# One sequence of maxima, the head blocks' subtraction on GpSimd, and value products two steps at a time

## The chip, the core and the metric

The kernel runs on one core of a Trainium2 chip. The metric is device time in microseconds (us) of one execution. Before the change the median of three runs is 3169.0 us (3166.71 to 3174.38).

## The reference, cut to what matters

```python
x = L0_attn_x                                  # (4, 2048, 256)
xn = layernorm(x)
x = x + attn(xn) + ffn(xn)

# attn: Q, K, V per token, 16 heads of 16; rope; softmax over the HEADS of one token
score = einsum('bsid,bsjd->bsij', Q, K) / sqrt(16)
out   = einsum('bsij,bsjd->bsid', softmax(score), V)

# ffn: h = rmsnorm(xn); latent attention over the sequence, then mixture of experts
c = h @ Wdkv; k = c @ Wuk; v = c @ Wuv; q = h @ Wq          # 16 heads of 16
scores = where(causal, q k^T / sqrt(16), -1e9)              # 2048 x 2048, per batch and head
y = xn + (softmax(scores) @ v) @ Wo
y = y + moe(rmsnorm(y))                                     # 8 experts, top 2
```

Two attentions matter here. The causal one over 2048 tokens is done for 4 x 16 heads. The one over the heads of a token (head blocks) is done for all 8192 tokens and is small and elementwise.

## The kernel before, in words

The kernel has stages that end in a barrier: projections (to about 458 us), attention (`phase2_attend`, to about 2086 us), then routing and experts. The change is in `phase2_attend` alone.

A **unit** is four heads of one batch, 16 units in all (`UNITS`). A unit has 40 **steps** (`STEPS`): for each of four chunks of 512 queries, the tiles of 128 keys up to the diagonal, 4, 8, 12 and 16 of them. The last four tiles of a chunk are diagonal and have 512, 384, 256 and 128 live queries. In a step TensorE makes scores in two halves (`scores`, L1094 on, L1109), each into its own two-bank tile `st_ps[u]`; ScalarE turns each half into probabilities (`exps`, L1030 on, L1036); TensorE multiplies them by the values into `pv_ps` (`values`, L1118 on, L1127, fp32, four tiles of 32 columns side by side). `scores` of step i waits until the exponential of step i - 1 has read the same half. `values` runs `LAG` = 2 steps behind, and there are `LAG + 1` probability buffers.

The softmax of a row needs its maximum before its scores can be made, for the negated maximum enters the scores as two more rows of the product. So while unit n is worked off, the scores of unit n + 1 are made a first time, with queries as rows, only to be reduced. This is cut in 72 **pairs** (`PAIRS`, `N_PAIR`), each of two ring banks (items). `score_pair` (L1078) fills two of the three banks of `ring_ps`; VectorE reduces each item (`reduce_item`, L971) and frees its bank. A pair waits for `ring_free` up to the first item of the pair before it. 60 pairs have items of 512 columns (one head, or 2 x 256); 12 are shorter.

`PAIRS_BY` says how many pairs are out after each step. It spreads the 72 pairs over the first 35 steps of the unit, two in most steps, three in some, and none in the last five (`AHEAD`). In a step TensorE issues scores, half of the step's pairs, the value products of step i - 2, and the rest of the pairs. After the last pair VectorE reduces the pieces to one negated maximum per row (`reduce_maxima`, L978), TensorE transposes it at step 36 (L1092), VectorE splits it in two bf16 rows (L986, L988), and SP stores these beside the next unit's queries.

GpSimd works on the head blocks, two a unit: products and sums for the scores (`score_heads`, L890 to L898), later the weighted values (`weigh_heads`, L905 to L927), and once a unit a quotient (`divide`, L938). Between them VectorE takes the maximum (L998) and subtracts it (L1000), at steps 12 and 20 of its own order (`SHIFT_AT`), and ScalarE takes the exponential (L1043) two steps later. SP loads the unit after next, stores sums and values, and follows `pv_done`.

Of the kernel before, what the change touches and what calls it, by code (L numbers as in the profile page):

```python
# [665 lines left out]
def phase2_attend(nc, apart, qk_heads, v_units, o, head_qkv, attn_rows, first_units):  # L666
# [17 lines left out]
    LAG = 2  # L684

    AHEAD = 5
    skipped = lambda c, kt: max(0, kt - TT * c) * P
    step_cost = [CT + CT - skipped(c, kt) for c, kt in STEPS[:N_STEP - AHEAD]]
    pair_cost = [P + 2 * heads * width for _, heads, (_, _, width) in PAIRS]
    PAIRS_BY = [sum(sum(pair_cost[:m + 1]) * sum(step_cost) <= sum(step_cost[:i + 1]) * sum(pair_cost)  # L690
                    for m in range(N_PAIR)) for i in range(N_STEP)]
    assert PAIRS_BY[N_STEP - AHEAD - 1] == N_PAIR

    with ExitStack() as ctx:
# [14 lines left out]
        piece_max = sb("p2_piece_max", [P, HG, KT, NC])  # L709
# [48 lines left out]
        SHIFT_AT = (12, 20)  # L758
# [7 lines left out]
        N_ITEM = 2 * N_PAIR + 1  # L766
        assert SLOTS * N_ITEM % RING == 0

        MAX_ITEM = N_ITEM - 1

        def ring_item(n, s, r):

            return N_ITEM * n + r, (N_ITEM * s + r) % RING

        def units(eng, body):

            for n in range(UNITS):
                body(n, n % SLOTS, (n - 1) // SLOTS, (n - 1) % SLOTS, n + 1 < UNITS)

        def first(n):  # L780
            return isinstance(n, int) and n == 0

        def next_round(j, k):

            return j + (k + 2) // SLOTS

        @block.sync
        def _(sp):
            def store_neg_rows(n, s):
                wait_apart(sp, ring_free, RING + ring_item(n - 1, 0, MAX_ITEM)[0] + 1, apart)  # L790
                store_neg(sp, q6[s], neg_hi, neg_lo, neg_stored)
# [63 lines left out]
        def _(pool):  # L855
# [7 lines left out]
            nc.gpsimd.memset(piece_max[:, :, :, :], -3e38).then_inc(consts, 1)  # L863
# [23 lines left out]
            def score_heads(m, u, loads, before):  # L887

                wait_apart(pool, head_loaded[u], 16 * loads, apart)
                step(nc.gpsimd.tensor_tensor(  # L890
                    terms[:, :, :, :], head_in[:, u, 0, :, :].unsqueeze(2).to_broadcast([P, H, H, DH]),
                    head_in[:, u, 1, :, :].unsqueeze(1).to_broadcast([P, H, H, DH]), ALU.mult), before + 1)
                width = DH // 2
                for k in range(STEPS_A - 1):
                    step(nc.gpsimd.tensor_tensor(terms[:, :, :, 0:width], terms[:, :, :, 0:width],  # L895
                                                 terms[:, :, :, width:2 * width], ALU.add), before + 2 + k)
                    width //= 2
                nc.gpsimd.tensor_tensor(head_s[:, u, :, :], terms[:, :, :, 0], terms[:, :, :, 1], ALU.add  # L898
                                        ).then_inc(head_scored, 1)
                wait_apart(pool, head_scored, m + 1, apart)  # L900

# [38 lines left out]
            def body(n):  # L940
                for u in range(2):
                    weigh_heads(2 * n + u, u, n, steps(2 * n + 2, 2 * n + u))
                    load_heads(2 * n + 2 + u, u)

                for u in range(2):
                    score_heads(2 * n + 2 + u, u, n + 2, steps(2 * n + 2 + u, 2 * n + 2))

            body(0)
            with pool.Fori(1, UNITS - 1) as n:
                body(n)  # L950
                divide(n - 1)
            for u in range(2):
                weigh_heads(2 * (UNITS - 1) + u, u, UNITS - 1, steps(2 * UNITS, 2 * (UNITS - 1) + u))
# [5 lines left out]
        def _(dve):  # L959
# [7 lines left out]
            def reduce_item(m, half, g, bank):  # L967
                h, heads, (i, pc, width) = PAIRS[m]
                h += half * PAIR
                dve.wait_ge(ring_filled, g + 1)  # L970
                nc.vector.tensor_reduce(piece_max[:, h:h + heads, i, pc],  # L971
                                        ring_ps[bank][:, 0:heads * width].rearrange("p (h k) -> p h k", h=heads), AX_X,
                                        ALU.max).then_inc(ring_free, 1)

            def reduce_maxima(n, last_item):

                dve.wait_ge(ring_free, RING + last_item + 1)
                nc.vector.tensor_reduce(neg_max[:, 0:HG * KT], piece_max[:, :, :, :].rearrange("p h i c -> p (h i) c"), AX_X, ALU.max, negate=True  # L978
                                        ).then_inc(neg_max_done, 1)

            def split_maxima(n, g, bank):

                dve.wait_ge(ring_filled, g + 1)

                dve.wait_ge(neg_stored, 64 * n)
                nc.vector.tensor_copy(neg_hi[:, :], ring_ps[bank][0:HG * KT, 0:P]).then_inc(neg_hi_done, 1)  # L986
                dve.wait_ge(neg_hi_done, n + 1)
                nc.vector.tensor_tensor(neg_lo[:, :], ring_ps[bank][0:HG * KT, 0:P], neg_hi[:, :], ALU.subtract  # L988
                                        ).then_inc(ring_free, 1)
# [5 lines left out]
            def shift_heads(m, u):  # L995
# [8 lines left out]
            def body(n, s, j, k, has_next):  # L1004
                done = 0
                for i in range(N_STEP):
                    if i in SHIFT_AT:
                        u = SHIFT_AT.index(i)
                        shift_heads(2 * n + u, u)
                    if i == INVERSE_AT and not first(n):  # L1010
                        invert_sums(n - 1)
                    upto = PAIRS_BY[i] if has_next else 0
                    for m in range(done, upto):
                        for half in range(2):
                            reduce_item(m, half, *ring_item(n, s, 2 * m + half))
                    if done < upto == N_PAIR:
                        reduce_maxima(n + 1, ring_item(n, s, MAX_ITEM - 1)[0])
                    done = upto
                    if has_next and i == N_STEP - AHEAD + 1:
                        split_maxima(n + 1, *ring_item(n, s, MAX_ITEM))  # L1020
            units(dve, body)

        @block.scalar
        def _(act):
# [26 lines left out]
            def body(n, s, j, k, has_next):  # L1051
                for i in range(N_STEP):
                    if i - 2 in SHIFT_AT:
                        u = SHIFT_AT.index(i - 2)
# [7 lines left out]
            units(act, body)  # L1062

        @block.tensor
        def _(pe):
            def score_pair(s, m, rnd, g, bank):

                h, heads, (i, pc, width) = PAIRS[m]
                banks = [ring_ps[(bank + half) % RING] for half in range(2)]
                if m == 0:  # L1070
                    pe.wait_ge(loaded[s], N_LOAD * (rnd + 1))
# [17 lines left out]
            def transpose_max(n, g, bank):  # L1089
                pe.wait_ge(neg_max_done, n + 1)  # L1090
                pe.wait_ge(ring_free, g + 1)
                nc.tensor.transpose(ring_ps[bank][:, 0:P], neg_max[:, :], ident[:, :]).then_inc(ring_filled, 1)  # L1092
# [41 lines left out]
            def body(n, s, j, k, has_next):  # L1134
                def maxima(first, end):

                    for m in range(first, end):
                        score_pair((s + 1) % SLOTS, m, next_round(j, k), *ring_item(n, s, 2 * m))

                done = 0  # L1140
                for i in range(N_STEP):
                    scores(n, s, i, 0)
                    scores(n, s, i, 1)
                    upto = PAIRS_BY[i] if has_next else 0
# [5 lines left out]
                    done = upto  # L1150
                    if has_next and i == N_STEP - AHEAD + 1:
                        transpose_max(n + 1, *ring_item(n, s, MAX_ITEM))
                for i in range(N_STEP - LAG, N_STEP):
                    values(n, s, i)
            units(pe, body)
# [909 lines left out]
```

## Time and profile before

| | before |
|---|---|
| median of three runs | 3169.0 us |
| the profiled execution | 3161.69 us |
| its span in the trace | 3160.2 us |
| TensorE busy (matmuls) | 2568.8 us, 81% |
| VectorE busy | 2379.8 us, 75% |
| GpSimd busy | 2236.2 us, 71% |
| ScalarE busy | 1543.0 us, 49% |
| attention stage | 461 to 2086 us |

Shares are averages over stages that have different limits. The profile's slices show TensorE, VectorE and GpSimd all at eight to nine tenths from about 460 to 1990 us, which is the attention stage up to its last unit; the last unit has no maxima to make. In the rows below a line such as L971 is a line of the kernel before, "idle" or a bracket behind a row is the time that the engine stood still before it and what ended that, and PEld is TensorE's loading of weights.

### The profile page before, as it was taken

The numbers are of one execution on the slowest core, as the hardware profiler recorded it, in microseconds if no ns is written. First come the engines' busy times: TensorE is split into PE (matmuls) and PEld (weight loads), VectorE is DVE, ScalarE is ACT, GpSimd is POOL, SyncE is SP. The second block draws the span as 40 slices with busy tenths as digits, with TensorE's granted clock in tenths as the row PEclk, the third lists the DMA queues.
The fourth block names the chain that finished last, engine by engine and source line by source line (L and its number), as shares of the span: only waits on it lengthen the run. The fifth ranks groups of instructions, "written<-read, shape, count | busy, mean of one in ns | idle before, by whom it ended". The sixth has DMA issues, their size and how long they took to land. (4 is left out here: it accounts for less than half of the span.)

```text
span 3160.2 us, 60322 instructions
## 1 busy us (share of the span) xinstructions
PE 2568.8 (81%) x21392; PEld 1318.1 (42%) x21392; DVE 2379.8 (75%) x3812; ACT 1543.0 (49%) x2314; POOL 2236.2 (71%) x1193
## 2 busy tenths in 40 slices
PE   7969978899989998899989998948749888999600
PEld 4534432333233333333233333217638777777500
DVE  4447759888988889888988889305657999999334
ACT  2222216666666666667666666822214444444200
POOL 4433339889888988888888988946746656666376
PEclk9979989999999999999999999977759999999855
DMA  6996542232322233222322220147756666666686
GB/s 195 201 299 200 171 145 63 51 75 80 85 72 62 77 83 78 56 81 79 82 62 75 80 81 24 33 140 245 237 192 220 208 201 201 207 211 206 210 248 203
DMA packets 346974, 435.68 MB, mean 138 GB/s; under 512 B 40859, under 2 KB 276861, under 8 KB 346749
## 3 DMA queue, kind: packets, MB, share of 16 engines
q1 hardware_dynamic: 300796, 350.81, 38.5%
q0 software_dynamic: 17920, 54.55, 5.4%
q10 hardware_dynamic: 28032, 27.27, 2.5%
q8 instruction: 147, 2.41, 0.3%
q14 instruction: 79, 0.64, 0.1%
HBM read 273.43 MB, written 158.47 MB: 137 GB/s over the span
## 5 line engine op out<-in xcount | busy, mean ns | idle before, releaser
L971 DVE TENSOR_REDUCE p_piece_max<-p_ring 128x1 f32<-128x512 f32 (+3 forms) x2160 | 1279.4, 653 | 163.2 <-PE p_ring L144 110.7
L1036 ACT ACTIVATE p_probs<-p_st 128x1024 f32<-128x1024 f32 (+3 forms) x1280 | 1076.7, 894 | 497.6 <-PE p_st L1109 295.6
L1109 PE MATMUL p_st<-unit_q,unit_k 64*128 64x512 bf16 (+3 forms) x3520 | 419.1, 348 | 16.5 <-POOL p_minus_one L869 11.5
L905 POOL TENSOR_TENSOR p_terms<-p_head_p,p_head_in 128x4096 f32<-128x4096 f32 x32 | 347.4, 10856 | 102.0 <-ACT p_head_p L1043 101.7
L1127 PE MATMUL p_pv<-p_probs,unit_vg 128*32 128x512 f32 (+3 forms) x3520 | 409.9, 542 | 0.0
L1739 POOL TENSOR_TENSOR p_pv<-p_pr,p_qkv 128x4096 f32<-128x4096 f32 x32 | 347.4, 10857 | 37.0 <-ACT p_pr L1837 36.4
L1078 PE MATMUL p_ring<-unit_k,unit_q 64*128 64x512 bf16 (+3 forms) x1600 | 273.1, 355 | 101.2 <-DVE p_piece_max L971 100.0
L1910 PE MATMUL p_y_ps<-p_w,p_hid 128*128 128x256 f32 x1152 | 284.1, 403 | 27.6 <-ACT p_hid L1850 27.5
L890 POOL TENSOR_TENSOR p_terms<-p_head_in 128x4096 f32<-128x4096 f32 x32 | 283.0, 8844 | 7.6 <-POOL p_head_s L898 4.4
L1897 PE MATMUL p_hid_ps<-p_rT,p_w 128*128 128x256 f32 x1152 | 263.4, 382 | 3.3 <-issue 2.2
L911 POOL TENSOR_TENSOR p_terms<-p_terms 128x2048 f32<-128x2048 f32 (+2 forms) x96 | 252.7, 2632 | 17.1 <-POOL p_terms L911 11.4
L895 POOL TENSOR_TENSOR p_terms<-p_terms 128x2048 f32<-128x2048 f32 (+2 forms) x96 | 252.0, 2625 | 17.1 <-POOL p_terms L895 11.4
L1910 PEld LDWEIGHTS p_y_ps<-p_w,p_hid 128*128 128x128 f32 x1152 | 227.6, 203 | 66.7 <-ACT p_hid L1850 34.3
L1078 PEld LDWEIGHTS p_ring<-unit_k,unit_q 64*128 64x128 bf16 x1600 | 70.8, 93 | 432.9 <-DVE p_piece_max L971 427.0
L1897 PEld LDWEIGHTS p_hid_ps<-p_rT,p_w 128*128 128x128 f32 x1152 | 219.9, 192 | 35.9 <-issue 5.5
L1109 PEld LDWEIGHTS p_st<-unit_q,unit_k 64*128 64x128 bf16 x3520 | 139.7, 95 | 197.3 <-ACT p_probs L1036 92.2
L1109 PE MATMUL p_st<-p_q,p_k 34*128 34x512 bf16 (+7 forms) x1600 | 188.2, 346 | 0.0
L1127 PE MATMUL p_pv<-p_probs,p_vg 128*32 128x512 f32 (+3 forms) x1600 | 186.3, 542 | 0.0
L1969 POOL DMA_INDIRECT p_ye<-expert_rows,p_pos x128 | 132.6, 1036 | 72.2 <-issue 71.9
L1078 PE MATMUL p_ring<-p_k,p_q 64*128 64x512 bf16 (+3 forms) x800 | 135.6, 352 | 49.7 <-DVE p_piece_max L971 49.1
L1775 DVE TENSOR_TENSOR p_prod<-p_q_ps,p_qkv 128x4096 f32<-128x4096 f32 x32 | 141.5, 4421 | 32.1 <-ACT p_q_ps L1830 32.1
L1384 POOL DMA_INDIRECT sorted_rows<-p_th,p_pos x128 | 134.0, 1047 | 37.5 <-issue 36.3
(194 smaller groups left out, 3603.8 us busy)
## 6 DMA issues: line engine op xcount, KB each, us to landing
p_w<-ffn_w SPq DMA_DIRECT2D x144, 512.0 KB, 5.1
qk_parts<-p_parts SPq DMA_DIRECT2D x64, 384.0 KB, 3.2
head_qkv<-p_heads SPq DMA_DIRECT2D x16, 1536.0 KB, 6.7
p_rows<-sorted_rows SPq DMA_DIRECT2D x72, 256.0 KB, 4.2
expert_rows<-p_y ACTq DMA_DIRECT2D x72, 256.0 KB, 5.6
unit_q<-qk_parts SPq DMA_DIRECT2D x132, 128.0 KB, 3.2
unit_k<-qk_parts SPq DMA_DIRECT2D x132, 128.0 KB, 3.6
p_x<-attn_x SPq DMA_DIRECT2D x32, 512.0 KB, 5.7
```

The lines of the kernel that those rows point to most:

```text
L890: step(nc.gpsimd.tensor_tensor(terms[:, :, :, :], head_in[:, u, 0, :, :].unsqueeze(2).to_broadcast([P, H, H, DH]), head_in[:, u, 1, :, :]. ...
L895: step(nc.gpsimd.tensor_tensor(terms[:, :, :, 0:width], terms[:, :, :, 0:width], terms[:, :, :, width:2 * width], ALU.add), before + 2 + k)
L905: step(nc.gpsimd.tensor_tensor(terms[:, :, :, :], head_p[:, u, :, :].unsqueeze(2).to_broadcast([P, H, DH, H]), head_in[:, u, 2, :, :].rear ...
L911: step(nc.gpsimd.tensor_tensor(terms[:, :, :, 0:width], terms[:, :, :, 0:width], terms[:, :, :, width:2 * width], ALU.add), before + 2 + k)
L971: nc.vector.tensor_reduce(piece_max[:, h:h + heads, i, pc], ring_ps[bank][:, 0:heads * width].rearrange("p (h k) -> p h k", h=heads), AX_X ...
L1036: nc.scalar.activation(probs[:, 2 * turn_of(s, i) + u, :, 0:width], st_ps[u][:, :, 0:width], ACT.Exp).then_inc(probs_done, 1)
L1078: last[half] = nc.tensor.matmul(banks[half][:, k * width:(k + 1) * width], q6[s][rows, h + k, i * P:(i + 1) * P], k6[s][rows, h + k, pc * ...
L1109: last = nc.tensor.matmul(st_ps[u][:, half, 0:width], k6[s][rows, PAIR * second + u, kt * P:(kt + 1) * P], q6[s][rows, PAIR * second + u, ...
L1127: last = nc.tensor.matmul(pv_ps[hh * VW:(hh + 1) * VW, skip:CT], vg[s][:, kt, hh * VW:(hh + 1) * VW], probs[:, 2 * turn_of(s, i) + hh % PA ...
L1739: nc.gpsimd.tensor_tensor(pv[:, u, :, :, :], pr[:, u, :, :].unsqueeze(2).to_broadcast([P, H, DH, H]), qkv[:, u, 2, :].rearrange("p (j d) - ...
L1897: last = nc.tensor.matmul(hid_ps[i][:, f * ROW_TILE:(f + 1) * ROW_TILE], w1[:, u, k, (2 * i + f) * P:(2 * i + f + 1) * P], rT[:, k, :], st ...
L1910: last = nc.tensor.matmul(y_ps[t][:, 0:D], hid[:, f, t * P:(t + 1) * P], w2[:, u, f, :], start=f == 0, stop=f == FB - 1)
```

## The change

Three things change in `phase2_attend`.

1. The pairs of all units form one sequence. The function `issued(n, i)` gives how many pairs of the whole kernel are out after step i of unit n. Pairs go on at the same rate through the end of a unit: the last six steps (`AHEAD` = 6) already make the first ten pairs of the unit after next. In unit 0 its 72 pairs are spread over 34 steps and ten more follow. The negation comes after the first pair of the next sequence and the transposition after the third. `piece_max` gets a second buffer, and items of the ring are counted over the whole kernel (`pair_item`, `turn_item`).
2. The head blocks' subtraction goes from VectorE to GpSimd (`shift_heads`), behind the products of the next two blocks and ahead of both weightings. VectorE keeps the maxima, at steps 12 and 14 (`HEADS_AT`).
3. `LAG` becomes 3, with four double buffers of probabilities, and the value products run only in odd steps, those of steps i - 3 and i - 2 together; the last two steps' follow after the loop.

With the new counting, pairs per step of a steady unit are 2 2 1 1 2 2 2 2 2 2 1 0 2 2 3 2 2 2 2 2 2 2 1 0 2 2 2 2 2 3 2 2 2 2 2 2 2 2 1 1 (before: 2 2 2 1 3 2 2 2 3 1 2 1 3 2 2 2 2 3 2 2 2 2 1 2 2 2 2 2 3 2 2 2 2 2 3 0 0 0 0 0).

```diff
-    LAG = 2
-    AHEAD = 5
...
+    LAG = 3
+    AHEAD = 6
+    TOTAL = N_PAIR * (UNITS - 1)
+    diagonal_step = lambda c, kt: kt >= TT * c
+    step_cost = [CT + P // 4 - max(0, kt - TT * c) * P + P // 16 * diagonal_step(c, kt) for c, kt in STEPS]
+    pair_cost = [HALF + heads * width for _, heads, (_, _, width) in PAIRS]
+    STEPS_BY = [sum(step_cost[:i + 1]) / sum(step_cost) for i in range(N_STEP)]
+    PAIRS_BY = [sum(pair_cost[:m + 1]) / sum(pair_cost) for m in range(N_PAIR)]
+    END = STEPS_BY[N_STEP - AHEAD - 1]
+    def issued(n, i):
+        share = STEPS_BY[i]
+        work = share / END if n == 0 and share < END else n + 1 - END + share
+        whole = int(work + 1e-9)
+        return min(TOTAL, N_PAIR * whole + sum(by <= work - whole + 1e-9 for by in PAIRS_BY))
+    NEGATED_AT = [min(N_PAIR * u + 1, TOTAL) for u in range(1, UNITS)]
+    TURNED_AT = [min(N_PAIR * u + 3, TOTAL) for u in range(1, UNITS)]
...
-        SHIFT_AT = (12, 20)
+        HEADS_AT = (12, 14)
...
+            def shift_heads(m, u):
+                wait_apart(pool, head_max_done, m + 1, apart)
+                nc.gpsimd.tensor_tensor(head_s[:, u, :, :], head_s[:, u, :, :],
+                                        head_max[:, u, :].unsqueeze(2).to_broadcast([P, H, H]), ALU.subtract
+                                        ).then_inc(head_shifted, 1)
...
             def body(n):
                 for u in range(2):
+                    shift_heads(2 * n + u, u)
+                for u in range(2):
                     weigh_heads(2 * n + u, u, n, steps(2 * n + 2, 2 * n + u))
...
-                dve.wait_ge(head_max_done, m + 1)
-                nc.vector.tensor_tensor(head_s[:, u, :, :], head_s[:, u, :, :],
-                                        head_max[:, u, :].unsqueeze(2).to_broadcast([P, H, H]), ALU.subtract
-                                        ).then_inc(head_shifted, 1)
...
-                    upto = PAIRS_BY[i] if has_next else 0
+                    done, upto = before_step(n, i), ISSUED[n][i]
                     cut = done + (upto - done + 1) // 2
                     maxima(done, cut)
-                    if i >= LAG:
+                    if i >= LAG and i % 2:
                         values(n, s, i - LAG)
+                        values(n, s, i - LAG + 1)
                     maxima(cut, upto)
-                for i in range(N_STEP - LAG, N_STEP):
+                for i in range(N_STEP - LAG + 1, N_STEP):
                     values(n, s, i)
```

## Rows read from the trace of the kernel before

**Rows 1.** Timelines: the attention stage's first and last work.
```profile
461.16 1.04 PE L1109 MATMUL p_st<-unit_q,unit_k 64*128 64x512 bf16 x4 [11.51 <-POOL p_minus_one L869]
...
2078.03 0.58 ACT L1049 COPY p_pv_sb<-p_pv 128x512 f32<-128x512 f32 x1 [0.97 <-PE p_pv L1127]
...
2083.70 2.35 POOL L938 TENSOR_TENSOR p_raw<-p_raw,p_spread 128x1024 f32<-128x1024 f32 x1
```
**Rows 2.** Tile of the negated maxima: min/median/max ns, first and last start in us.
```profile
L978 DVE TENSOR_REDUCE p_neg_max<-p_piece_max x15: 419/420/422, 561.7 to 1990.4; 128x64 f32<-128x256 f32 x15
```
**Rows 3.** Windows, unit 5: length, busy (count) PE, PEld, DVE, ACT, POOL; clock, DMA.
```profile
977.70:1079.60 101.90, 91.95 (x1063) 32.33 (x1061) 89.11 (x152) 69.77 (x86) 87.62 (x38) 1.00 0.30 75
```
**Rows 4.** Waits of PE, DVE and POOL in unit 5: total us, times, longest us.
```profile
PE p_ring L1078 <- DVE p_piece_max L971: 9.8, 15, 1.5
...
DVE p_piece_max L971 <- PE p_ring L144: 6.8, 3, 6.2
DVE p_neg_hi L986 <- PE p_ring L1092: 2.7, 1, 2.7
DVE p_piece_max L971 <- PE p_ring L1078: 2.1, 7, 0.7
...
POOL p_terms L905 <- ACT p_head_p L1043: 6.8, 1, 6.8
```
**Rows 5.** Groups by form, DVE, unit 5: busy us, mean ns, idle us before, releaser.
```profile
L971 DVE TENSOR_REDUCE p_piece_max<-p_ring 128x1 f32<-128x512 f32 x112 | 69.7, 682 | 2.9 <-PE p_ring L1078 2.1
...
L1000 DVE TENSOR_TENSOR p_head_s<-p_head_s,p_head_max 128x256 f32<-128x256 f32 x2 | 1.9, 945 | 0.1
```
**Rows 6.** Timeline of PE, one full step: start us, us, instructions.
```profile
1046.94 0.39 PE L1078 MATMUL p_ring<-unit_k,unit_q 64*128 64x512 bf16 x2
1047.17 1.03 PE L1109 MATMUL p_st<-p_q,p_k 64*128 64x512 bf16 x8
1048.12 0.39 PE L1078 MATMUL p_ring<-unit_k,unit_q 64*128 64x512 bf16 x2
1048.43 1.07 PE L1127 MATMUL p_pv<-p_probs,p_vg 128*32 128x512 f32 x8
1049.43 0.39 PE L1078 MATMUL p_ring<-unit_k,unit_q 64*128 64x256 bf16 x4
...
1049.78 1.03 PE L1109 MATMUL p_st<-p_q,p_k 64*128 64x512 bf16 x8
```
**Rows 7.** Timeline of PE, two pairs side by side in a step of three.
```profile
1050.73 0.39 PE L1078 MATMUL p_ring<-unit_k,unit_q 64*128 64x512 bf16 x2
1051.92 0.39 PE L1078 MATMUL p_ring<-unit_k,unit_q 64*128 64x512 bf16 x2 [0.80 <-DVE p_piece_max L971]
```
**Rows 8.** Two lines over the whole span: min/median/max ns, first and last start.
```profile
L1000 DVE TENSOR_TENSOR p_head_s<-p_head_s,p_head_max x32: 424/1450/5604, 495.8 to 2026.6; 128x256 f32<-128x256 f32 x32
...
L924 POOL TENSOR_TENSOR p_head_o<-p_head_o,p_head_inv x32: 619/620/622, 530.4 to 2081.8; 128x256 f32<-128x256 f32 x32
```
**Rows 9.** Timeline of PE, value products of three steps in one block.
```profile
1078.13 1.50 PE L1127 MATMUL p_pv<-p_probs,p_vg 128*32 128x384 f32 x24
1079.57 0.39 PE L1109 MATMUL p_st<-unit_q,unit_k 64*128 64x512 bf16 x2
```
**Rows 10.** Timelines of ACT and PEld: exponentials, and a score that waits for one.
```profile
1046.22 1.02 ACT L1036 ACTIVATE p_probs<-p_st 128x1024 f32<-128x1024 f32 x1
1047.81 1.94 ACT L1036 ACTIVATE p_probs<-p_st 128x1024 f32<-128x1024 f32 x2 [0.57 <-PE p_st L1109]
...
2058.26 3.91 ACT L1036 ACTIVATE p_probs<-p_st 128x1024 f32<-128x1024 f32 x4 [0.27 <-PE p_st L1109]
...
2060.26 0.11 PEld L1109 LDWEIGHTS p_st<-unit_q,unit_k 64*128 64x128 bf16 x4 [0.56 <-ACT p_probs L1036]
```
**Rows 11.** Cores: the span and the mean granted clock.
```profile
core 0: 3160.2 us, clock 0.925
```
**Rows 12.** Timeline of POOL, end of the second head block's scores in unit 0.
```profile
502.00 0.62 POOL L898 TENSOR_TENSOR p_head_s<-p_terms 128x256 f32<-128x256 f32 x1 [0.18 <-POOL p_terms L895]
```

More of the change, by code:

```diff
@@ L683, in phase2_attend, with before_step @@
     RING = 3
-    LAG = 2
-    AHEAD = 5
[L687 to L692, printed above, removed]
+    LAG = 3
[12 more added lines that the diff above has]
+        return min(TOTAL, N_PAIR * whole + sum(by <= work - whole + 1e-9 for by in PAIRS_BY))
+    ISSUED = [[issued(n, i) for i in range(N_STEP)] for n in range(UNITS)]
+    assert all(ISSUED[n][N_STEP - AHEAD - 1] == N_PAIR * (n + 1) for n in range(UNITS - 1))
+    NEGATED_AT = [min(N_PAIR * u + 1, TOTAL) for u in range(1, UNITS)]
+    TURNED_AT = [min(N_PAIR * u + 3, TOTAL) for u in range(1, UNITS)]
+    def before_step(n, i):
+        return ISSUED[n][i - 1] if i else ISSUED[n - 1][N_STEP - 1] if n else 0
     with ExitStack() as ctx:
@@ L764, in phase2_attend, with pair_item, turn_item, units @@
         assert SLOTS * N_STEP % (LAG + 1) == 0
[L766 to L775, printed above, removed]
-            for n in range(UNITS):
[L778 to L785, printed above, removed]
+        def pair_item(p):
+            return 2 * p + sum(at <= p for at in TURNED_AT)
+        def turn_item(u):
+            return 2 * TURNED_AT[u - 1] + u - 1
+        def units(body):
+            for n in range(UNITS):
+                body(n, n % SLOTS)
         @block.sync
@@ L789, in store_neg_rows @@
             def store_neg_rows(n, s):
-                wait_apart(sp, ring_free, RING + ring_item(n - 1, 0, MAX_ITEM)[0] + 1, apart)
+                wait_apart(sp, ring_free, RING + turn_item(n) + 1, apart)
                 store_neg(sp, q6[s], neg_hi, neg_lo, neg_stored)
@@ L861, in _ @@
             nc.gpsimd.memset(neg_max[:, :], 0.0)
-            nc.gpsimd.memset(piece_max[:, :, :, :], -3e38).then_inc(consts, 1)
+            nc.gpsimd.memset(piece_max[:, :, :, :, :], -3e38).then_inc(consts, 1)
             wait_apart(pool, consts, 1, apart)
@@ L951, in _ @@
                 divide(n - 1)
+            for u in range(2):
+                shift_heads(2 * (UNITS - 1) + u, u)
             for u in range(2):
@@ L993, in invert_sums, with head_maxima, body @@
                 nc.vector.reciprocal(inverse[:, :], sums[:, :]).then_inc(inverse_steps, 1)
-            def shift_heads(m, u):
+            def head_maxima(m, u):
                 dve.wait_ge(head_scored, m + 1)
                 nc.vector.tensor_reduce(head_max[:, u, :], head_s[:, u, :, :], AX_X, ALU.max).then_inc(head_max_done, 1)
-                dve.wait_ge(head_max_done, m + 1)
-                nc.vector.tensor_tensor(head_s[:, u, :, :], head_s[:, u, :, :],
-                                        head_max[:, u, :].unsqueeze(2).to_broadcast([P, H, H]), ALU.subtract
-                                        ).then_inc(head_shifted, 1)
-            def body(n, s, j, k, has_next):
-                done = 0
+            def body(n, s):
                 for i in range(N_STEP):
[L1007 to L1010, printed above, removed]
+                    if i in HEADS_AT:
+                        u = HEADS_AT.index(i)
+                        head_maxima(2 * n + u, u)
+                    if i == INVERSE_AT and n:
                         invert_sums(n - 1)
-                    upto = PAIRS_BY[i] if has_next else 0
-                    for m in range(done, upto):
+                    for p in range(before_step(n, i), ISSUED[n][i]):
                         for half in range(2):
[L1015 to L1021, printed above, removed]
+                            reduce_item(p, half)
+                        if p + 1 in NEGATED_AT:
+                            reduce_maxima(1 + NEGATED_AT.index(p + 1))
+                        if p + 1 in TURNED_AT:
+                            split_maxima(1 + TURNED_AT.index(p + 1))
+            units(body)
         @block.scalar
@@ L1061, in body, with score_pair @@
                 copy_pv(n, NC - 1)
-            units(act, body)
+            units(body)
         @block.tensor
         def _(pe):
-            def score_pair(s, m, rnd, g, bank):
+            def score_pair(p):
+                n, m, g = 1 + p // N_PAIR, p % N_PAIR, pair_item(p)
+                s = n % SLOTS
                 h, heads, (i, pc, width) = PAIRS[m]
-                banks = [ring_ps[(bank + half) % RING] for half in range(2)]
+                banks = [ring_ps[(g + half) % RING] for half in range(2)]
                 if m == 0:
-                    pe.wait_ge(loaded[s], N_LOAD * (rnd + 1))
+                    pe.wait_ge(loaded[s], N_LOAD * (n // SLOTS + 1))
                 pe.wait_ge(ring_free, g + 2)
@@ L1087, in score_pair, with transpose_max @@
                     last[half].then_inc(ring_filled, 1)
-            def transpose_max(n, g, bank):
+            def transpose_max(n):
+                g = turn_item(n)
                 pe.wait_ge(neg_max_done, n + 1)
                 pe.wait_ge(ring_free, g + 1)
-                nc.tensor.transpose(ring_ps[bank][:, 0:P], neg_max[:, :], ident[:, :]).then_inc(ring_filled, 1)
+                nc.tensor.transpose(ring_ps[g % RING][:, 0:P], neg_max[:, :], ident[:, :]).then_inc(ring_filled, 1)
             def scores(n, s, i, u):
@@ L1132, in _, with maxima, body @@
             pe.wait_ge(consts, 2)
[L1134 to L1140, printed above, removed]
+            def maxima(first, end):
+                for p in range(first, end):
+                    score_pair(p)
+                    if p + 1 in TURNED_AT:
+                        transpose_max(1 + TURNED_AT.index(p + 1))
+            def body(n, s):
                 for i in range(N_STEP):
@@ L1143, in body @@
                     scores(n, s, i, 1)
[L1144 removed]
+                    done, upto = before_step(n, i), ISSUED[n][i]
                     cut = done + (upto - done + 1) // 2
                     maxima(done, cut)
[L1147 removed]
+                    if i >= LAG and i % 2:
                         values(n, s, i - LAG)
+                        values(n, s, i - LAG + 1)
                     maxima(cut, upto)
[L1150 to L1153 removed]
+                for i in range(N_STEP - LAG + 1, N_STEP):
                     values(n, s, i)
[L1155 removed]
+            units(body)
 ROW_TILE = 256
```

32 lines of the change are left out of this document (17 added, 15 removed).

## The prediction

> **What bounds the kernel now.** I read four views in this order: busy time by stage, waits by engine inside one unit, the costs of single operations, and the order of instructions on TensorE. The change touches the attention stage alone. It starts at 461.2 us and ends with GpSimd's last product, 2083.70 + 2.35 = 2086.1 us; ScalarE ends its last copy at 2078.6 us [rows 1]. From one unit's negated maxima to the next is (1990.4 - 561.7) / 14 = 102.05 us [rows 2], and in the stretch from the start of unit 5 to the start of unit 6 TensorE is busy 91.95, VectorE 89.11 and GpSimd 87.62 of 101.9 us [rows 3]. No engine is full, so the waits decide. VectorE waits 6.8 + 2.7 + 2.1 us for TensorE, TensorE 9.8 us for VectorE, GpSimd 6.8 us for ScalarE's head exponential [rows 4]. The two long waits of VectorE (6.2 and 2.7 us) are the last five steps of a unit, which carry no maxima. In the other 35 steps VectorE, TensorE and a ring of three banks hold each other: a score pair gives VectorE two reductions of 69.7 / 112 = 0.62 us [rows 5], about 0.60 in a long run. GpSimd's work is 101.9 - 6.8 = 95.1 us a unit.
>
> **The steady step before.** Scores take 0.95 us, a pair followed by value products 0.31, value products 1.00, a pair followed by scores 0.23 (0.35 with its masks): 2.49 us with two pairs [rows 6]. VectorE needs 4 x 0.60 = 2.40 for the same step. One is as full as the other, and the two pairs lie 1.3 and 1.2 us apart, which is what three banks want: a pair may be written when the first item of the pair before it has been reduced. Where two pairs stand side by side, the second waits: 1050.73 to 1051.92 us, 0.80 us idle [rows 7].
>
> **Part 1, maxima in one sequence.** The 72 pairs of a unit are spread over 40 steps, where 35 carried them, and the transposed maxima come three pairs late, so VectorE no longer sits through 6.2 + 2.7 us [rows 4]. That offers up to 8.9 us a unit. The transposition stays about five steps ahead of the next unit's first score, so the stores of the maxima are as well hidden as now. The second buffer of piece maxima costs one longer memset, nothing in the loop. Loads of a unit are issued by the middle of the unit two before it and its pairs start at step 34, so I add no wait. Unit 0 gets 82 pairs and unit 14 gets 62.
>
> **Part 2, subtraction to GpSimd.** VectorE loses two instructions, 1.9 us in this unit [rows 5]. Its durations run from 0.42 to 5.60 us with a median of 1.45 [rows 8], though the shape never changes, so something holds it. The Trainium skill (SBUF — State Buffer, Who interferes with whom) says that a VectorE instruction with two SBUF inputs contends with a GpSimd instruction that reads SBUF; the spread agrees, and by it the whole hold goes, which those 1.9 us already contain. GpSimd gains two of 0.62 us (nearest row: the same shape with the same broadcast, [rows 8]) and two gaps: 1.6 us, so 96.7 us a unit. Behind its new wait for the head maxima are queued the value products of the head blocks; VectorE makes those maxima at steps 12 and 14, ScalarE's exponential stood at step 14 before too, and GpSimd has slack as long as a unit takes over 96.7 us. Cost now: nothing. If all other waits went, this engine would be the bound, at about 97.
>
> **Part 3, value products of two steps together.** Call an even step and the odd one behind it a couple. Gain first. The last three steps' value products already stand in one block (384, 256 and 128 columns, 768 in all) and take 1.44 us to the next score [rows 9]; one full block of 512 takes 1.00 [rows 6]. So 256 columns are 0.44 us, and a block has 0.12 us besides its columns; the pair before a block costs 0.08 more than one before scores. Each of the 18 merges saves these 0.20 us, 3.6 us a unit on TensorE, and a double block of 1024 columns takes 1.88 us. The Trainium skill (TensorEngine Tiling (Array Packing), Key Properties) says that a change of tiling mode drains TensorE; by it merging pays, and these 0.20 us are the drain as the rows show it.
>
> Against it stand two waits that the value products covered.
> - ScalarE: an exponential starts 1047.81 - 1047.17 = 0.64 us after the first score of its step, the second 0.97 later, and each lasts 1.02 [rows 6, 10]. A score waits for the exponential that frees its bank: the one that began at 2058.26 + 0.97 ends at 2060.25, and the weights load at 2060.26 [rows 10]. So with the couple starting at 0, the odd step's second score can't start before 0.64 + 0.97 + 1.02 = 2.63 and ends at 3.10, where the work (0.95 + two pairs 0.46 + 0.95) would be done at 2.36.
> - The ring: the couple's pairs stand A, B (even step, side by side), C before the double block, D behind it. A pair's matmuls last 0.39 us [rows 7] before its first item is reduced, some 0.42 with the step between engines, and a freed bank is written 0.12 later (the pairs of [rows 7] are 1.19 apart). A starts at 0.95 and its items are reduced from 1.39 (after D's of the couple before) to 1.99 and 2.59; B starts at 2.11, its first item is done at 3.19, and C starts at 3.31. Then 0.31 to the values, 1.88 for the double block, D at 5.50, the next couple at 5.73, say 5.7. VectorE has B's second item and C's two, 1.8 us, to cover the 2.6 us from C to D's first item; it idles 0.9.
>
> A full couple so takes 5.7 us, where two steps took twice 2.49, or 2.61 with a masked pair as the one of [rows 6].
>
> **The sum for a unit.** Of 20 couples nine are full (9 x 5.70 = 51.3) and three are diagonal ones of widths 512 and 384 behind full values (3 x 5.75 = 17.3). Three full ones have small values behind them and go by VectorE, 3 x 4.8 = 14.4. The first has no values at all: 4.75. The narrow ones (256 and 128) take 3.55, 3.55, and 3.75 with a second pair. The last, with its tail, takes 4.4. Two couples have a fifth pair, 1.2 each. Total 105.4. VectorE's side of the same: busy 89.1 - 1.9 = 87.2, idle 12 x 0.9 and 7.7 in the narrow couples, 105.7; at 0.60 us a reduction and no break it would be 103. Masks and the transposition add about 2, the 12 pairs shorter than full take as much off. I take 105.0 a unit, +2.95 on 102.05: 15 x 2.95 = 44. Unit 0's ten more pairs cost 12 and unit 14 gives 2 back: +10. The last unit has no pairs: a full couple then ends with its double block at 3.10 + 0.08 + 1.88 = 5.06, where ScalarE paces two steps at 4 x 0.97 + 0.27 = 4.15 now [rows 10]. Twelve such couples are +11, but GpSimd, now 7.5 us behind ScalarE at the end [rows 1], covers all but 3. Sum: +57 us. The profiled execution took 3161.7 us (span 3160.2, [rows 11]); the median of the runs is 7.3 more. So 3219 in a like execution and 3226 for the median.
>
> **Rivals.**
> - Faster, GpSimd as the bound. If full couples come out at 5.0 us or less, the unit costs what GpSimd needs, 97.0: 15 x -5.05 = -76, plus 7 at the two ends, 3100 us. For it: 8.9 us of VectorE's waits do go, and TensorE has 3.6 us less to do. Against: two pairs side by side wait 0.80 us in the trace, and that is now the pattern of 18 even steps. It decides from a full couple under 5.3 us, where the unit comes below 101.
> - Even. The new gaps eat just what the old ones gave, 101.5 us a unit: 3161 plus the ends, 3160 to 3178 us. This needs couples of about 5.4.
> - Worse. The couples come out as derived, reductions keep 0.62 us or the isolated 0.68, and masks and head maxima fall on the ring's chain: 107.5 us a unit, 3264 us.
> - The heads couple the engines. VectorE and ScalarE now queue at steps 12 to 16 behind GpSimd. At 96.7 us of GpSimd work against 105 there is no price; in unit 0 the second block's scores arrive at 502.6 us [rows 12] and VectorE may stand 3 to 5 us, inside my 10.
>
> **How the numbers follow.** Forecast and its worse variant 0.72 (0.60 and 0.12), even 0.11, faster 0.17. The predicted time is the forecast's, 3226. Its own range is 3190 to 3250. The range of 8 in 10 reaches down into the even case and up to the worse one: 3155 to 3265. About 0.3%, 9.5 us, is what a measurement of this kernel can tell from no change: faster 0.17, same 0.10, slower 0.73.
>
> **What would show it.** The distance between two negated maxima should be about 105 us, not 102 or 97. VectorE's 6.2 and 2.7 us waits should be gone, and some 12 waits of 0.7 to 1.1 us a unit should stand behind the double blocks. TensorE should show an idle of 0.7 to 1.0 us before the second of two adjacent pairs in nearly every even step, and in the last unit one of 0.5 us before the second score of odd steps. The value products should be rows of 16 matmuls that take 1.9 us. GpSimd's wait for the head exponential should grow to some 8 us. I would be wrong if VectorE's bank comes free earlier than its reductions say, if the double block is much shorter than 1.88 us, or if TensorE's clock moved.

## The result, and the profile after

The changed kernel takes 3275.1 us (median of 4 runs, 3271.0 to 3275.8) where the kernel before takes 3171.6 us beside it: ratio 1.0325, 95% interval 1.0307 to 1.0343. It is 3.3% slower, 103.5 us. The direction was forecast; the size was not, for 3226 us was the forecast and 3265 us the upper end.

The profile page of the changed kernel: the first line is the span, the others are busy time, share and number of instructions.

```profile
span 3269.4 us, 60368 instructions
...
PE 2553.3 (78%) x21392; PEld 1351.6 (41%) x21392; DVE 2325.0 (71%) x3780; ACT 1550.0 (47%) x2314; POOL 2255.4 (69%) x1225
```

The negated maxima, as [rows 2] showed them for before:

```profile
L995 DVE TENSOR_REDUCE p_neg_max<-p_piece_max x15: 408/409/420, 573.0 to 2079.8; 128x64 f32<-128x256 f32 x15
```

(2079.8 - 573.0) / 14 = 107.63 us a unit against 102.05. Unit 4 in the windows view (length, then busy PE, PEld, DVE, ACT, POOL, clock), to be read against [rows 3], and the waits of PE, DVE and POOL in it, against [rows 4]:

```profile
910.60:1017.30 106.70, 90.21 (x1063) 34.49 (x1061) 86.26 (x150) 70.26 (x86) 87.31 (x39) 1.00 0.28 71
```
```profile
DVE p_piece_max L988 <- PE p_ring L1090: 14.1, 13, 2.3
DVE p_piece_max L988 <- PE p_ring L144: 6.1, 6, 1.6
...
POOL p_head_s L910 <- DVE p_head_max L1015: 12.0, 2, 6.1
```

TensorE is busy 1.7 us less than in [rows 3] (the forecast had 3.6 us less for it to do) and VectorE 2.9 us less (1.9 forecast). The waits of 6.2 and 2.7 us are gone. In their place VectorE waits 19 times, 20.2 us in all, where it waited 11.6. GpSimd's slack has grown from 6.8 to 12.0 us, so it bounds nothing. It stands before the subtraction, on VectorE's head maxima, and not on ScalarE's head exponential, where 8 us were forecast.

One full couple of steps on TensorE, then VectorE beside its end (start, length, instructions, in brackets the idle time before):

```profile
1030.89 1.03 PE L1122 MATMUL p_st<-p_q,p_k 64*128 64x512 bf16 x8
1031.84 0.39 PE L1090 MATMUL p_ring<-unit_k,unit_q 64*128 64x512 bf16 x2
1033.03 0.39 PE L1090 MATMUL p_ring<-unit_k,unit_q 64*128 64x512 bf16 x2 [0.81 <-DVE p_piece_max L988]
1033.26 1.03 PE L1122 MATMUL p_st<-p_q,p_k 64*128 64x512 bf16 x8
1034.23 0.39 PE L1090 MATMUL p_ring<-unit_k,unit_q 64*128 64x512 bf16 x2
1034.55 1.92 PE L1140 MATMUL p_pv<-p_probs,p_vg 128*32 128x512 f32 x16
1036.40 0.39 PE L1090 MATMUL p_ring<-unit_k,unit_q 64*128 64x512 bf16 x2
1036.63 0.60 PE L1122 MATMUL p_st<-p_q,p_k 64*128 64x512 bf16 x4
```
```profile
1029.86 6.10 DVE L988 TENSOR_REDUCE p_piece_max<-p_ring 128x1 f32<-128x512 f32 x10
1036.83 0.69 DVE L988 TENSOR_REDUCE p_piece_max<-p_ring 128x1 f32<-128x512 f32 x1 [0.86 <-PE p_ring L1090]
```

The couple takes 1036.63 - 1030.89 = 5.74 us. The second of the adjacent pairs waits 0.81 us, the double block takes 1.85 us to the next pair, and VectorE idles 0.86 us behind it.

Where the span's 109.2 us come from: 11.3 us up to the first negation (573.0 against 561.7), 14 units of 5.58 us = 78.1, then 12.2 from the last negation to the end of the stage, and the rest, 7.6 us, behind it. The last unit's first score comes 16.1 us behind the last negation, where it came 8.4 us behind it, and the stage now ends with ScalarE, 5.0 us after GpSimd, where GpSimd ended it ([rows 1]). The next stage's first work starts 9.5 us after the end, where it was 6.6. The time after that is 4.8 us longer, 1072.3 us against 1067.5. No view shows a cause, and it lies between 1068.0 and 1071.8 us in the experiments below, whatever was changed in the attention. So part of these 7.6 us can belong to the two executions that were profiled and not to the change: the medians lie 103.5 us apart, the profiled spans 109.2.

```profile
2187.06 0.58 ACT L1059 COPY p_pv_sb<-p_pv 128x512 f32<-128x512 f32 x1 [1.93 <-PE p_pv L1140]
...
2197.12 0.31 POOL L1362 MEMSET p_zeros<- 128x256 f32 x1 [14.45 <-POOLq L710]
```

### The profile page after: what moved, and what is told of

Same layout as the page of the kernel before. It is cut to its first block and busy times, and to the rows that moved or that the text cites. A ratio compares the mean times of both kernels' runs of the same rounds, so it can differ in the third digit from the quotient of the medians.

```text
span 3269.4 us, 60368 instructions
## 1 busy us (share of the span) xinstructions
PE 2553.3 (78%) x21392; PEld 1351.6 (41%) x21392; DVE 2325.0 (71%) x3780; ACT 1550.0 (47%) x2314; POOL 2255.4 (69%) x1225
## 5 line engine op out<-in xcount | busy, mean ns | idle before, releaser
L1140 PE MATMUL p_pv<-p_probs,unit_vg 128*32 128x512 f32 (+3 forms) x3520 | 373.9, 546 | 0.0
L1140 PE MATMUL p_pv<-p_probs,p_vg 128*32 128x512 f32 (+3 forms) x1600 | 170.1, 546 | 0.0
L1140 PEld LDWEIGHTS p_pv<-p_probs,unit_vg 128*32 128x32 f32 x3520 | 94.4, 111 | 160.3 <-issue 104.0
```

The lines of the kernel that those rows point to most:

```text
L1140: last = nc.tensor.matmul(pv_ps[hh * VW:(hh + 1) * VW, skip:CT], vg[s][:, kt, hh * VW:(hh + 1) * VW], probs[:, 2 * turn_of(s, i) + hh % PA ...
```

## The experiments

In the table, "us a unit" is the distance from the first negated maximum to the last, divided by 14, and comes from one profiled execution of each kernel. Theory A: the double value products are the whole loss. They leave even steps without cover for the score's wait on ScalarE and for the wait of adjacent pairs, and starve VectorE behind the block. Rivals: the sequence or the heads' waits couple the engines; the ring is the only wait; TensorE's clock is what costs. Each time is a median beside runs of the kernel before on the same chip, between 3170 and 3172 us.

| kernel | time us | ratio to before (95%) | us a unit |
|---|---|---|---|
| changed kernel | 3275.1 | 1.0325 (1.0307 to 1.0343) | 107.6 |
| parts 1 and 2, no doubling | 3123.7 | 0.9849 (0.9833 to 0.9866) | 98.3 |
| doubling alone | 3370.2 | 1.0629 (1.0611 to 1.0646) | 114.8 |
| sequence alone | 3146.5 | 0.9921 (0.9905 to 0.9938) | 100.1 |
| subtraction alone | 3150.2 | 0.9939 (0.9922 to 0.9955) | 100.4 |
| no doubling, lag of three steps | 3131.0 | 0.9878 (0.9862 to 0.9895) | 98.8 |
| changed, block split by a pair | 3309.2 | 1.0440 (1.0423 to 1.0457) | 110.0 |
| no doubling, pairs in three places | 3124.6 | 0.9861 (0.9845 to 0.9877) | 98.3 |

### Without the doubling

```diff
-    LAG = 3
+    LAG = 2
...
-                    if i >= LAG and i % 2:
+                    if i >= LAG:
                         values(n, s, i - LAG)
-                        values(n, s, i - LAG + 1)
...
-                for i in range(N_STEP - LAG + 1, N_STEP):
+                for i in range(N_STEP - LAG, N_STEP):
```

> The changed kernel with value products again in every step, two steps late, with three probability buffers; the sequence of maxima and GpSimd's subtraction stay. Theory A (the double blocks are the whole loss: they starve VectorE for 0.9 us a couple behind a ring of three banks): from one negated maximum to the next 97 to 99 us, near GpSimd's own 96.7; full couples about 5.0; time 3090 to 3125 us. Theory B (the loss comes from the sequence or from the heads' waits at steps 12 and 14): the unit stays at 105 or more, 3230 us or more. Theory C (TensorE's clock is what costs, and it falls by itself): the dips stay at one in about two units, each about 2 us.

```profile
L995 DVE TENSOR_REDUCE p_neg_max<-p_piece_max x15: 408/409/420, 564.2 to 1939.9; 128x64 f32<-128x256 f32 x15
```

The unit is (1939.9 - 564.2) / 14 = 98.3 us and the time 3123.7 us. The sequence and GpSimd's subtraction are in it, so the first rival is out: they don't cost, they gain 49 us. On top of them the doubling costs 151 us. From the first negation to the last TensorE waits 89.3 us for VectorE's reductions (218.2 in the changed kernel) and GpSimd 34.6 us for the head maxima, 6.4 and 2.5 us a unit:

```profile
PE p_ring L1090 <- DVE p_piece_max L988: 89.3, 195, 1.1
...
POOL p_head_s L910 <- DVE p_head_max L1015: 34.6, 15, 6.1
```

The same kernel measured again:

> The changed kernel with value products in every step, again, for a narrower interval: the unit 98.3 us, 3118 to 3128 us, ratio to before 0.984 to 0.986. A ratio over 0.99 would say that its first result was chance.

3122.4 us, ratio 0.9854 (0.9838 to 0.9871), and again 98.2 us a unit. This is the version to keep; it is faster than the kernel before and the changed one.

### The doubling alone

The same three places changed the other way round in the kernel before.

> The kernel before with the double value products and the fourth buffer alone. Theory A: full couples with four pairs go from 5.0 to 5.7, the couples without pairs at the unit's end to 5.06, the unit from 102.05 to 111 to 114 us, 3290 to 3340 us. Theory B: as the merging saves TensorE 3.6 us a unit, the unit gets shorter or stays, 3115 to 3170 us.

```profile
L978 DVE TENSOR_REDUCE p_neg_max<-p_piece_max x15: 419/420/421, 572.7 to 2180.1; 128x64 f32<-128x256 f32 x15
```

3370.2 us and 114.8 us a unit: 198 us lost, more than the 120 to 170 expected. A part of what is over is TensorE's clock, below: the units in which it doesn't fall are 112.3 us long, inside the expected 111 to 114. In units without a fall the doubling costs 10.4 us here (112.3 against 101.9) and 8.6 us on top of the other two parts (106.6 against 98.0). So it costs more where 72 pairs stand in 35 steps than where they have 40, and the other two parts, which gain 49 us without it, gain 95 us on top of it.

### The sequence alone, and the subtraction alone

The first is the kernel without the doubling, with VectorE's subtraction put back and the head blocks at steps 12 and 20. The second is the kernel before with these lines, and without VectorE's subtraction; its second head maximum so moves from step 20 to step 14 as well:

```diff
-        SHIFT_AT = (12, 20)
+        SHIFT_AT = (12, 14)
...
+                for u in range(2):
+                    shift_heads(2 * n + u, u)
```

> The sequence of maxima alone, with the subtraction on VectorE at steps 12 and 20 and value products in every step. Theory A: VectorE's waits of 6.2 and 2.7 us go, the unit is 97 to 99 us, 3090 to 3125 us. Theory B: new waits of the same size come in their place, 102 us a unit, 3160 to 3180 us.

> The kernel before with the subtraction on GpSimd alone, maxima at steps 12 and 14. Theory A: VectorE's 1.9 us a unit go where VectorE and the ring set the pace: 100.3 us a unit, 3135 to 3150 us. Theory B (the new wait couples the engines): GpSimd waits longer and VectorE stands still at step 14; no gain, or up to 3190 us.

The sequence gives 26 us, not 45 to 80: the unit is 100.1 us, between the two theories. Of the 8.9 us that VectorE waited at the end of a unit, 2.0 come out of the unit's length. The subtraction gives 22 us, 100.4 us a unit, as expected (100.3). The two add: 26 + 22 = 48, and together they gave 49.

### The lag without the doubling

The changed kernel with `LAG` = 3 and the fourth buffer, and value products one step at a time.

> The changed kernel with LAG = 3 and its fourth buffer, but value products one step at a time in every step. Theory A (only the doubling costs): as without part 3, unit 98.3 us, 3115 to 3130 us. Theory B (the longer lag or the fourth buffer costs): 3150 us or more.

3131.0 us, ratio 0.9878 (0.9862 to 0.9895), (1946.8 - 564.1) / 14 = 98.8 us a unit. That is 1 us over theory A's range and 7 us over the kernel with a lag of two, but far below theory B's 3150. The extra buffer and the longer lag cost little; that the value products of two steps are made in the odd step is what costs.

### VectorE made fast, in both kernels

```diff
-   ring_ps[...][:, 0:heads * width].rearrange("p (h k) -> p h k", h=heads)
+   ring_ps[...][:, 0:heads * width].rearrange("p (h k) -> p h k", h=heads)[:, :, 0:width // 2]
...
-   st_ps[u][:, :, 0:width], ACT.Exp
+   st_ps[u][:, :, 0:width], ACT.Exp, scale=0.0
```

> The changed kernel with VectorE's piece maxima taken over half of each item's columns, and the exponentials at scale 0 so that all stays finite (the softmax weights of the causal attention are left out). An item should cost about 0.33 us, not 0.60. Theory A (two waits under the double block: the ring's 5.7 us, and behind it ScalarE's): full couples fall from 5.7 only to 5.5, paced by the score that waits for an exponential, 3.10 + 0.31 + 1.88 + 0.23; the unit 99 to 100 us, not 106.6. Theory B (the ring is all): full couples fall to TensorE's own 4.8 and the unit to GpSimd's 96.7. Clock: with fewer waits of TensorE the dips should get rarer, if waits bring them.

> The same cut in the kernel before (the softmax weights of the causal attention are left out). VectorE and the ring no longer set the pace; full couples stay 5.0, since TensorE's own work is 2.49 us a step, and what goes is the second pair's wait and the gap at the unit's end: the unit is GpSimd's 95 to 97 us. If instead the unit stays at 102, VectorE was never part of the bound.

Each was executed once. In the changed kernel the unit falls to (1974.0 - 566.0) / 14 = 100.6 us, the time to 3167.4 us; in the kernel before to (1907.7 - 561.0) / 14 = 96.2 us and 3083.4 us. Both leave out the softmax weights of the causal attention, so their times serve only to tell the waits apart. A reduction of 512 columns, now of 256, takes 0.42 us at the mean of a unit, where it took 0.68 [rows 5] (0.33 expected). A full couple of the changed kernel with fast reductions, and the wait of TensorE's weight load (PEld) in it:

```profile
1056.37 1.03 PE L1122 MATMUL p_st<-p_q,p_k 64*128 64x512 bf16 x8
1057.24 0.38 PE L1090 MATMUL p_ring<-unit_k,unit_q 64*128 64x512 bf16 x2
1058.14 0.39 PE L1090 MATMUL p_ring<-unit_k,unit_q 64*128 64x512 bf16 x2 [0.52 <-DVE p_piece_max L988]
1058.37 1.25 PE L1122 MATMUL p_st<-p_q,p_k 64*128 64x512 bf16 x8
1059.45 0.38 PE L1090 MATMUL p_ring<-unit_k,unit_q 64*128 64x512 bf16 x2
1059.76 1.92 PE L1140 MATMUL p_pv<-p_probs,p_vg 128*32 128x512 f32 x16
1061.62 0.39 PE L1090 MATMUL p_ring<-unit_k,unit_q 64*128 64x512 bf16 x2
1061.84 1.03 PE L1122 MATMUL p_st<-p_q,p_k 64*128 64x512 bf16 x8
```
```profile
1059.00 0.11 PEld L1122 LDWEIGHTS p_st<-p_q,p_k 64*128 64x128 bf16 x4 [0.54 <-ACT p_probs L1046]
```

It takes 1061.84 - 1056.37 = 5.47 us, where 5.5 was forecast for a couple paced by ScalarE and 4.8 for one without any wait. The adjacent pair still waits 0.52 us for VectorE, where it waited 0.81. But the end is set by the exponential: the weights of the odd step's second score are loaded at 1059.00, 2.63 us after the start of the couple (2.63 forecast), and its scores end at 3.08 us (3.10 forecast); with the pair's wait alone they would have ended 0.13 us earlier (1.77 for the pair's start, 0.23 and 0.95). So the rival "the ring is all" is out: the unit is 100.6 us (99 to 100 expected), not GpSimd's 96.7. The double block loses to two waits that lie over each other: taking one away leaves the other 0.27 us behind it. The kernel before falls to 96.2 us, as forecast; GpSimd waits 1.3 us a unit there for the head exponential, where it waited 6.8. With fast reductions the changed kernel is still 84 us behind the kernel before.

The wait on ScalarE also stands alone in the last unit of the changed kernel, which has no pairs:

```profile
2129.83 1.04 PE L1122 MATMUL p_st<-unit_q,unit_k 64*128 64x512 bf16 x8
2131.55 0.61 PE L1122 MATMUL p_st<-unit_q,unit_k 64*128 64x512 bf16 x4 [0.68 <-ACT p_probs L1046]
2132.47 0.61 PE L1122 MATMUL p_st<-unit_q,unit_k 64*128 64x512 bf16 x4 [0.31 <-ACT p_probs L1046]
2133.01 1.92 PE L1140 MATMUL p_pv<-p_probs,unit_vg 128*32 128x512 f32 x16
...
2134.86 1.04 PE L1122 MATMUL p_st<-unit_q,unit_k 64*128 64x512 bf16 x8
```

5.03 us for two steps; 5.06 was worked out, and before it is 3.91 + 0.27 = 4.18, four exponentials with their wait [rows 10].

### The block split by a pair

```diff
                     if i >= LAG and i % 2:
                         values(n, s, i - LAG)
+                        maxima(cut, upto)
                         values(n, s, i - LAG + 1)
-                    maxima(cut, upto)
+                    else:
+                        maxima(cut, upto)
```

> The changed kernel with the odd step's second lot of pairs moved between its two value products, which so stand apart but still both in the odd step. Theory A (what counts is how long VectorE is without a pair and that the even step has no value products to cover its waits; the merging itself is worth 0.2 us a block): the gap only moves, from behind the double block to behind the second value product (0.31 + 1.00 + 0.95 us from D to the next A), and the 0.2 us are lost: full couples 5.9 us, the unit 108 to 110 us, 3290 to 3330 us. Theory B (the length of the double block alone starves VectorE): with 1.0 us blocks the couple falls back toward 5.0, the unit toward 99 to 101 us, below 3180 us.

3309.2 us, ratio 1.0440 (1.0423 to 1.0457), (2116.8 - 577.0) / 14 = 110.0 us a unit, as theory A has it. A full couple without masks takes 5.88 us (5.9 forecast), against 5.74. The length of the block by itself is not what starves VectorE: with full blocks of 1.0 us TensorE stands idle as long as before, 16.7 us a unit against 16.5. Merging is even worth nearly its 0.2 us a block: splitting costs 34 us, and in units without a fall of the clock (below) 109.7 us against 106.6, 0.17 us for each of 18 blocks.

### Pairs in three places

```diff
                     scores(n, s, i, 0)
+                    early = done + (upto - done) // 3
+                    maxima(done, early)
                     scores(n, s, i, 1)
```

(on the kernel without the doubling)

> Parts 1 and 2 without doubling, and in steps with three pairs the first of them between the two halves of the scores, so that no two pairs stand side by side. Theory A (side-by-side pairs wait for the ring): TensorE's waits on VectorE fall from 6.7 us a unit to 3 to 5, the unit from 98.3 to 97 to 97.8 us, 3105 to 3118 us. Rival: the second half of the scores comes later and ScalarE loses what the ring gains, 3120 to 3130 us.

3124.6 us, ratio 0.9861 (0.9845 to 0.9877), (1943.4 - 567.4) / 14 = 98.3 us: nothing. TensorE's waits on VectorE from the first negation to the last are 87.4 us, 6.2 a unit where 3 to 5 were expected, against 89.3 us in the kernel without the doubling. They only come as more and shorter ones, 224 of at most 0.8 us against 195 of at most 1.1:

```profile
PE p_ring L1090 <- DVE p_piece_max L988: 87.4, 224, 0.8
```

So theory A's step from "adjacent pairs wait" to "spreading them gains" fell. VectorE is busy 1219 of 1376 us here; that a wait avoided at one pair is then paid at the next is how I read it, and no run separates it from the rival's loss on ScalarE.

### What the clock does

TensorE's granted clock over the units between the first and the last negation, one window for each kernel: changed, without the doubling, doubling alone.

```profile
573.00:2079.80 1506.80, 1275.86 (x14778) 484.94 (x14774) 1207.48 (x2099) 982.29 (x1203) 1232.74 (x545) 0.99 0.26 68
```
```profile
564.20:1939.90 1375.70, 1280.50 (x14774) 452.37 (x14770) 1219.45 (x2100) 975.65 (x1203) 1237.04 (x541) 1.00 0.28 74
```
```profile
572.70:2180.10 1607.40, 1308.92 (x14806) 488.59 (x14802) 1224.59 (x2128) 979.76 (x1205) 1223.47 (x518) 0.97 0.25 64
```

Finer windows show what the means hide: short falls of some 3.5 us to the lower of the clock's two levels, a granted clock of 0.50, which is 1.2 GHz instead of 2.4. In stretches of 4 us, from the first negation to the last of one profiled execution of each kernel, they are:

| kernel | falls | clock missing, us | TensorE idle, us a unit |
|---|---|---|---|
| before | 2 | 3.4 | 9.9 |
| changed | 10 | 17.0 | 16.5 |
| doubling alone | 24 | 40.9 | 21.3 |
| block split by a pair | 5 | 8.6 | 16.7 |
| no doubling, two executions | 3 and 2 | 5.0 and 3.4 | 6.8 |
| sequence alone | 5 | 8.5 | 8.4 |
| subtraction alone | 0 | 0 | 8.5 |
| changed, fast reductions | 0 | 0 | 10.9 |

One fall of the changed kernel:

```profile
1265.00:1269.00 4.00, 2.18 (x25) 0.81 (x22) 4.00 (x9) 3.27 (x5) 1.63 (x2) 1.00 0.45 81
1269.00:1273.00 4.00, 4.00 (x28) 1.06 (x31) 2.63 (x5) 2.24 (x3) 4.00 (x1) 0.60 0.00 0
```

TensorE is busy 2.18 of 4 us, waiting for VectorE, and then its clock falls: the mean of the next 4 us is 0.60. The double block under it takes 3.0 us, not 1.85. Ahead of it VectorE took the second head maximum between its reductions. In the 10 us before each of the ten falls TensorE was busy 0.74 to 0.81 of the time, against a mean of 0.85.

But such a stretch doesn't always bring a fall. Seven of the ten falls stand at this same place of a unit, and the other seven units have none there. Two neighbouring units, 10 us before that place and 4 us behind it:

```profile
1044.50:1054.50 10.00, 7.40 (x92) 2.94 (x86) 8.42 (x17) 6.61 (x9) 2.66 (x3) 1.00 0.35 79
1054.50:1058.50 4.00, 4.00 (x26) 0.86 (x22) 2.24 (x4) 2.24 (x3) 4.00 (x1) 0.57 0.01 4
1152.80:1162.80 10.00, 7.40 (x92) 2.95 (x86) 8.42 (x17) 6.60 (x8) 2.69 (x3) 1.00 0.28 71
1162.80:1166.80 4.00, 4.00 (x38) 1.13 (x34) 3.05 (x6) 2.64 (x4) 4.00 (x1) 1.00 0.04 10
```

What a fall costs can be read from the units. The five of the changed kernel without one are 106.6 us each, those with one up to 108.3, the one with two 109.0; over all 14 it is 13.9 us. Theory C as stated ("it falls by itself, one in two units") is out, since the kernel without the doubling has 3 and 2 falls in 14 units, not seven. What decides a fall stays open. One execution of each kernel was profiled, and the two of the kernel without the doubling differ by one fall, so only large differences say something. The kernel with the most idle time, the doubling alone, has the most falls; but the split block has the idle time of the changed kernel and half its falls, and fast reductions leave more idle time than the kernel before has and no fall. So idle time by itself doesn't set the number, and no run changed the clock alone.

## Why the prediction was right in kind and short in size

**What held.** The double block's mechanism held number by number: full couple 5.7 forecast, 5.74 measured; adjacent pair's wait 0.8 and 0.81; VectorE's gap 0.9 and 0.86 (though it waits 19 times in a unit, where 12 were forecast); double block 1.88 and 1.85; the last unit's couple 5.06 and 5.03. VectorE's long waits at the unit's end did go, GpSimd stayed off the bound (though its wait stands elsewhere than forecast), and parts 1 and 2 alone do make the kernel faster. ScalarE now ends the stage, as worked out.

**The term that failed** is the unit, 105.0 us in the sum and 107.6 measured: masks and transposition were set off against short pairs, and the clock was put at nothing. The ends, also mis-sized, are the third part.

- The netting. The couples added to 105.4, and I lowered this, setting the 12 short pairs against masks and the transposition. The unit shown above has the full clock and is 106.6 us long, from its first score to that of the next. In it, from the starts of its even steps, the seven full couples behind full values that have four pairs take 5.74, 5.86, 5.73, 5.86, 5.63, 5.86 and 6.24 us, 5.85 in the mean: the masks of a couple cost 0.1 and the transposed maxima 0.4. With the two that have a fifth pair these couples take 54.9 us, where the sum had 53.7; all others together take 51.7 us, as in the sum. Short pairs give back 0.1 us in the couple of 5.63 and 0.3 in a diagonal one of 5.49, not the 2 us for which I counted them. 1.64 us x 14 = 23 us.
- The clock. I took it as fixed, and only in the last sentence named it as what would prove me wrong. The falls make the 14 units 13.9 us longer than without them, say 14. The trace of before held the hint, in its two falls; the one at 1342 us stands in a unit of 103.1 us, where its neighbours have 101.9.
- Unit 0 and the ends. Up to the first negation the changed kernel loses 11.3 us, as the sum had it (12). From the last one on it loses 12.2, where the sum had about 4, since the last unit starts later behind the last negation and ScalarE now ends it. Another 7.6 us lie behind the stage, where the sum had none. Together 31 us, where my sum had 57 - 14 x 2.95 = 16 for all that.

The netting, the clock and these ends are 23 + 14 + 15 = 52, and 109.2 - 57 = 52 us of the span were not forecast.

**The range.** 3275 us lies 10 us over the upper end, 3265. The case called "worse" has nearly the right numbers, 107.5 us a unit and 3264 us, but that is in part luck: it had masks and head maxima on the ring's chain and slower reductions, and nothing for the clock, which is 1.0 of the measured 107.6, nor for the time behind the stage. I gave it 0.12 because each of its parts was small by itself. They are all of one sign, and the range should have gone over it.

**The rivals.** GpSimd as the bound would have needed the doubling to be free: without it the unit is 98.3 us against GpSimd's 96.7, and the time 3124, not 3100. The even case didn't come. The Trainium skill (TensorEngine Tiling (Array Packing), Key Properties) says that a change of tiling mode drains TensorE. The rows agree that each block costs something besides its columns: a double block takes 1.85 us, two single ones 2.00, and the split block 0.17 us more. That this is the drain, no run shows, and it is a small part of what the order of work costs, 151 us. The Trainium skill (SBUF — State Buffer, Who interferes with whom) says that a VectorE instruction with two SBUF inputs contends with a GpSimd instruction that reads SBUF. That moving the subtraction was worth 22 us alone fits it, though no run here took the contention away by itself.

## What to carry to other kernels

A block of work on a shared in-order engine may be what hides two other waits. Before putting two such blocks together, write down what each covers, and work out the couple of steps with the block gone from one of them: here the saving was 0.2 us a block, and two covers lost were worth 0.7 us a couple. Where a producer feeds a short ring, compare the longest stretch without a feed to the work that the ring holds (2.6 us against 1.8). When small unknowns all lie on one side of a sum, add them rather than net them.

## What was not expected of the hardware

TensorE's granted clock falls for some 3.5 us at a time in an engine that is busy 81 to 93% of the time. In the changed kernel it waits at most 1.1 us at a time for the ring between the first negation and the last. A change of a few per cent in how the work lies took the number of falls from 2 in 14 units to 10, and to 24 with the doubling alone, each worth about 1.4 us in the changed kernel. The same stretch of work brought a fall in seven units and none in the seven others.
